# The gate's product with s and its sum with x on GpSimd instead of VectorE, in an eight-core recurrent layer

**Profile.** One profiled execution on the slowest core, in us unless ns is written; L12 is line 12 of the kernel. 1 busy time (PEld: TensorE's weight loads), 2 busy tenths in 40 slices (PEclk: granted clock), 3 DMA queues, 4 the chain that ended last, 5 costly groups with the idle time before them and its releaser, 6 DMA issues.

```text
span 1636.4 us, 48424 instructions; the slowest of 8 cores (1628.2 to 1636.4 us)
## 1 busy us (share of the span) xinstructions
PE 1387.0 (85%) x18298; PEld 951.5 (58%) x18298; DVE 676.0 (41%) x1094; ACT 1336.0 (82%) x1965; POOL 245.0 (15%) x429
## 2 busy tenths in 40 slices
PE   2796897898999989999997777779999999999951
PEld 1453555555555555555554444447888888888731
DVE  2454222222222231212221000002489999999976
ACT  2185776898999989999999999995778888888852
POOL 3333100000000000000000000000243443425340
PEclk9998999999999999999999999999999999999985
DMA  8423640100100310000000000001022433333243
GB/s 207 125 91 97 105 88 15 41 15 21 34 22 21 58 36 21 15 15 20 23 15 15 15 8 9 15 9 59 1 79 80 131 101 117 117 117 118 88 131 117
DMA packets 55181, 98.71 MB, mean 60 GB/s; under 512 B 3632, under 2 KB 36656, under 8 KB 54576
## 3 DMA queue, kind: packets, MB, share of 16 engines
q1 hardware_dynamic: 52800, 84.47, 16.7%
q0 software_dynamic: 2160, 11.14, 4.3%
HBM read 73.18 MB, written 33.55 MB: 65 GB/s over the span
## 4 chain that ended last, share of the span: by engine, by line
PE 55%; ACT 13%; DVE 12%; issue 9%; DVEq 8%; DMA 2%; POOL 0%; ACTq 0%; SPq 0%; POOLq 0%
PE PS L692 16%; PE PS L708 14%; ACT PB L880 9%; PE PS L675 9%; PE PS L746 5%; PE PS L732 5%; PE PS L667 4%; DVEq L1197 2%; DVE AVS L1118 2%; DMA XT<-x 2%; DVEq L1223 1%; DVE TY L1235 1%; ACT TY L983 1%; DVEq L1234 1%; PE PS L758 1%
## 5 line engine op out<-in xcount | busy, mean ns | idle before, releaser
L880 ACT ACTIVATE PB<-PS 128x1024 bf16<-128x1024 f32 (+2 forms) x1024 | 912.9, 1101 | 95.8 <-PE PS L692 82.3
L692 PE MATMUL PS<-QT,KT 64*128 64x256 bf16 x3632 | 342.3, 274 | 65.0 <-ACT PB L880 57.4
L708 PE MATMUL PS<-VB,PB 128*128 128x66 bf16 x7264 | 322.7, 194 | 23.5 <-DVE AVS L1118 22.3
L708 PEld LDWEIGHTS PS<-VB,PB 128*128 128x128 bf16 x7264 | 257.7, 98 | 143.0 <-issue 140.7
L692 PEld LDWEIGHTS PS<-QT,KT 64*128 64x128 bf16 x3632 | 137.0, 94 | 239.3 <-issue 212.6
L675 PE MATMUL PS<-XB,WP 128*128 128x512 bf16 (+2 forms) x800 | 224.1, 379 | 25.7 <-DVE VB L1112 14.7
L1118 DVE COPY AVS<-PS 128x264 f32<-128x264 f32 x128 | 55.1, 431 | 402.0 <-PE PS L708 400.8
L746 PE MATMUL PS<-H,W 128*128 128x256 bf16 x1536 | 189.3, 279 | 21.0 <-ACT H L925 19.8
L732 PE MATMUL PS<-XB,W 128*128 128x256 bf16 x1536 | 204.5, 272 | 0.0
L746 PEld LDWEIGHTS PS<-H,W 128*128 128x128 bf16 x1536 | 150.9, 100 | 49.2 <-issue 26.6
L732 PEld LDWEIGHTS PS<-XB,W 128*128 128x128 bf16 x1536 | 148.9, 98 | 16.9
(11 more groups left out here) (112 smaller groups left out, 1372.8 us busy)
## 6 DMA issues: line engine op xcount, KB each, us to landing
XT<-x SPq DMA_DIRECT2D x32, 512.0 KB, 5.1
s_s<-SST SPq DMA_DIRECT2D x64, 256.0 KB, 2.2
XF<-x SPq DMA_DIRECT2D x32, 512.0 KB, 4.4
SF<-s_s SPq DMA_DIRECT2D x32, 512.0 KB, 5.5
out<-Y SPq DMA_DIRECT2D x32, 512.0 KB, 6.3
WP<-wp POOLq DMA_DIRECT2D x8, 768.0 KB, 10.0
W<-w POOLq DMA_DIRECT2D x1, 2048.0 KB, 23.2
W<-w POOLq DMA_DIRECT2D x1, 1024.0 KB, 29.2
```

Of the source, the lines that this page charges most:

```text
L692: i = TE.matmul(PS[:, 1024 * P.slot[g] + 256 * b:1024 * P.slot[g] + 256 * (b + 1)], k_at(p, nt, nt + 1)[hh * 64:(hh + 1) * 64, :], q[hh * ...
L708: i = TE.matmul(BANK[6][:, (2 * j + hh) * VW:(2 * j + hh + 1) * VW], PB[g % NPB][:, b * 256 + j * 128:b * 256 + (j + 1) * 128], v_at(p, nt ...
L880: SE.activation(out=PB[g % NPB][:, 256 * lo:256 * hi], in_=PS[:, 1024 * P.slot[g] + 256 * lo:1024 * P.slot[g] + 256 * hi], func=AF.Exp, bi ...
```

**Starting point.**

- time, median of 3 runs: 1636.31 us (1635.04 to 1637.81)
- the profiled execution's own time: 1637.9 us
- its span on the slowest core: 1636.4 us
- spans of the eight cores: 1628.2 to 1636.4 us
- TensorE matmul busy: 1387.0 us (85%)
- ScalarE busy: 1336.0 us (82%)
- VectorE busy: 676.0 us (41%)
- GpSimd busy: 245.0 us (15%)

**Reference program.**

```python
def reference(x, W_kqv, cn_w1..cn_b4, gc_w1..gc_b3, adaptive_range):   # x: 8 x 4096 x 1024
    xn = layernorm(x)
    s = attention(xn, W_kqv)              # 16 heads, ALiBi bias, softmax
    gf = global_net(xn.mean(axis=1))      # three small layers, sigmoid
    out = xn
    for _ in range(3):
        tf = coupling_net(out)            # 1024 -> 1024 -> 512 -> 256 -> 1, GELU, sigmoid
        coupling = 0.1 + adaptive_range * (0.7 * gf + 0.3 * tf - 0.5) * 2.0
        out = out + coupling * twist(out)   # twist permutes four quarters, with signs
    g = silu(out)
    return x + s * g
```

**Change tried.** In `gate`, VectorE keeps only (TY + 1) * Y. GpSimd multiplies it with SF (into SF) and adds XF (into Y), in a new function `gate_out`. Its list is reordered into the same loop of rounds: the two `gate_out` of group k-3 come ahead of the tiny operations of group k-1 (now `gate_lines`). The next tanh into TY waits for GpSimd's product (`gSG`), the stores and loads of SyncE for GpSimd's sum (`gOut`). The two drains between VectorE's operations go with them.

```diff
@@ sp_program
                 if e >= 1:
-                    SY.wait_ge(vG, t - 1)
+                    SY.wait_ge(gOut, t - 1)
@@ gp_program
-        steps = 0
-        GP.wait_ge(vGF, 2)
-        for e in range(NE):
+        def gate_lines(e):
...
+        def gate_out(t):
+            k = t % 2
+            GP.wait_ge(vG, t + 1)
+            GP.wait_ge(sSF[k], 16 * (t // 2 + 1))
+            GP.tensor_tensor(out=SF[k][:], in0=TY[:], in1=SF[k][:], op=AOP.mult).then_inc(gSG, 1)
+            GP.wait_ge(gSG, t + 1)
+            GP.tensor_tensor(out=Y[k][:], in0=SF[k][:], in1=XF[k][:], op=AOP.add).then_inc(gOut, 1)
+
+        GP.wait_ge(vGF, 2)
+        for k in range(NE + 3):
+            if k >= 3:
+                gate_out(2 * (k - 3))
+                gate_out(2 * (k - 3) + 1)
+            if 1 <= k <= NE:
+                gate_lines(k - 1)
@@ act_program, tanh_y
             if t >= 1:
-                SE.wait_ge(vG, t)
+                SE.wait_ge(gSG, t)
@@ dve_program, gate
             VE.wait_ge(aTY, t + 1)
-            VE.scalar_tensor_tensor(out=TY[:], in0=TY[:], scalar=1.0, in1=Y[k][:], op0=AOP.add, op1=AOP.mult)
-            VE.wait_ge(sSF[k], 16 * (t // 2 + 1))
-            VE.drain()
-            VE.tensor_tensor(out=TY[:], in0=TY[:], in1=SF[k][:], op=AOP.mult)
-            VE.drain()
-            VE.tensor_tensor(out=Y[k][:], in0=TY[:], in1=XF[k][:], op=AOP.add).then_inc(vG, 1)
+            VE.scalar_tensor_tensor(out=TY[:], in0=TY[:], scalar=1.0, in1=Y[k][:], op0=AOP.add,
+                                    op1=AOP.mult).then_inc(vG, 1)
```

More of the change, by code:

```diff
@@ L386, in build_program @@
     sXF, sSF = [sem(f"sXF{i}") for i in range(2)], [sem(f"sSF{i}") for i in range(2)]
-    vY, aTY, vG = sem("vY"), sem("aTY"), sem("vG")
+    vY, aTY, vG, gSG, gOut = sem("vY"), sem("aTY"), sem("vG"), sem("gSG"), sem("gOut")
     sOut = [sem(f"sOut{i}") for i in range(2)]
@@ L593, in gp_program @@
                              op0=AOP.mult, op1=AOP.add).then_inc(gStep, 1)
-            GP.wait_ge(gStep, steps + 1)
+            GP.wait_ge(gStep, 7 * e + 1)
             GP.tensor_tensor(out=m2, in0=cpl[:, 0:2], in1=cpl[:, 2:4], op=AOP.mult)
             GP.tensor_tensor(out=b2, in0=cpl[:, 0:2], in1=cpl[:, 2:4], op=AOP.add).then_inc(gStep, 1)
-            GP.wait_ge(gStep, steps + 2)
+            GP.wait_ge(gStep, 7 * e + 2)
             GP.tensor_scalar(out=a2, in0=m2, scalar1=-1.0, scalar2=1.0, op0=AOP.mult, op1=AOP.add).then_inc(gStep, 1)
-            GP.wait_ge(gStep, steps + 3)
+            GP.wait_ge(gStep, 7 * e + 3)
             GP.tensor_tensor(out=s2, in0=a2, in1=b2, op=AOP.add)
@@ L604, in gp_program @@
             GP.tensor_tensor(out=z1[:, 2:4], in0=a2, in1=rc, op=AOP.mult).then_inc(gStep, 1)
-            GP.wait_ge(gStep, steps + 4)
+            GP.wait_ge(gStep, 7 * e + 4)
             GP.tensor_scalar(out=z0[:, 4:6], in0=z0[:, 2:4], scalar1=-1.0, scalar2=0.0, op0=AOP.mult, op1=AOP.add)
@@ L611, in gp_program @@
             GP.tensor_tensor(out=z1[:, 6:8], in0=d2, in1=nm, op=AOP.mult).then_inc(gStep, 1)
-            GP.wait_ge(gStep, steps + 5)
+            GP.wait_ge(gStep, 7 * e + 5)
             GP.tensor_scalar(out=z1[:, 8:10], in0=z0[:, 6:8], scalar1=-1.0, scalar2=0.0,
                              op0=AOP.mult, op1=AOP.add).then_inc(gStep, 1)
-            GP.wait_ge(gStep, steps + 6)
+            GP.wait_ge(gStep, 7 * e + 6)
             GP.tensor_scalar(out=gtmp[:], in0=z1, scalar1=cab[:, 1:2], scalar2=0.0,
                              op0=AOP.mult, op1=AOP.add).then_inc(gStep, 1)
-            GP.wait_ge(gStep, steps + 7)
+            GP.wait_ge(gStep, 7 * e + 7)
             GP.tensor_tensor(out=z0, in0=z0, in1=gtmp[:], op=AOP.add)
@@ L621, in gp_program @@
                              op0=AOP.mult, op1=AOP.add).then_inc(gLin, 1)
-            steps += 7
+        def gate_out(t):
[12 more added lines that the diff above has]
+                gate_lines(k - 1)
     def pe_program():
```

**Outcome.** The edit cost 2.7% of the run time.

With the product and the sum on GpSimd the kernel takes 1678.9 us (median of 4 runs, 1677.02 to 1680.37), against 1635.67 us before in the same comparison: a ratio of 1.0266, with a 95% interval of 1.0248 to 1.0283. The change makes the kernel 2.7% slower, some 43 us. In some executions one die ran slower, at a lower granted clock (0.83 against 0.97 in one of them); the ratios leave these out, the medians do not.

The account below looks back on a forecast made before the run. TensorE, busy 28.16 of 28.44 us a round, was taken to bound the kernel, VectorE close behind. Thirteen rounds 2 us longer (26 us) plus 6 us of tail on 1636 gave 1668 us, between 1640 and 1692.

Parts of the forecast that it names:

- That VectorE would be held as GpSimd was seen to be held: In the pipelined rounds, VectorE's two-input operations stand still while a large GpSimd operation runs, as GpSimd's 128x2 operations did (1.17 to 1.19 us).
- The price of GpSimd's operation: GpSimd's two-input pass over 128x1024 in the gate: 2.4 us, twice its one-input 1.20 us; four a round are 9.6 us.
- VectorE's need per round: In a full round VectorE needs 26.20 - 4.9 + 9.6 us, less 0.8, plus 0.3: 30.4 us, 2 us above the round.
- hand-overs: Term in VectorE's need per round: some 0.3 us added.
- allowance for one-input operations: Term in VectorE's need per round: about 0.8 us of GpSimd's time falls under one-input operations and is subtracted.
- The tail: After 1550 us, past the full rounds, the moved operations are in the chain itself: some 6 us more.
- The other side, 1632 us if VectorE did not wait: VectorE's 4.9 us fall away, TensorE regains 0.28 us in each of thirteen rounds: about 1632 us; chance of faster 0.16.

**Why the direction and the mechanism were right, and what was mis-sized.**

**The main cause.** The kernel is slower because VectorE stands still while GpSimd reads its tiles. In one round of the changed kernel four groups of VectorE's unchanged operations are stretched: two scalings of the couplings, on 128x256, from 0.41 to 1.58 and to 2.45 us; a product of couplings, on 128x256, from 0.42 to 2.55; and a pair of products on 128x1024, which make the next cycle's input, from 2.36 to 4.33 us; together 7.3 us. What the change takes off VectorE is 5.2 us a round, some 2.6 us a tile: from the start of (TY + 1) * Y to that of VectorE's next other work it was 3.75 us and is 1.14. The difference is 2.1 us; VectorE's wait for ScalarE grows by 0.3 us (1.12 us for the coupling's tanh, where it was 0.8 us for that of the gate); and the round went from 28.44 to 30.87 us, by 2.4. Over thirteen rounds, 2.2 us each in the mean, it is 28.9 us. Two runs bear the cause out from both sides. With the whole gate on VectorE and unused reads on GpSimd beside it, the kernel took 1742.1 us, 107 us more than before. With every wait of the changed kernel and fills that read nothing, longer than the operations that they stood for, it took 1634.1 us, and its rounds 28.02 us. For the operations with two inputs, 4.1 of the 7.3 us, this shows that it is GpSimd's reads that hold them: beside fills they take their times of before. The scalings of the couplings, 3.2 of the 7.3 us, were held by fills as well, so for them it is shown that GpSimd's work holds them, not that its reads do.

The Trainium skill (SBUF — State Buffer, Who interferes with whom) states that a VectorE instruction with two SBUF inputs contends with a GpSimd instruction that reads SBUF, not with one that only writes it, and that the one that starts later is held. The traces here agree on both halves: the products that make the next cycle's input take 2.13 us on average in place of 1.22 beside reads, 1.22 us beside fills.

**That VectorE would be held as GpSimd was seen to be held: right.** The trace before showed only GpSimd's tiny operations waiting (1.17 us in place of 0.19). That VectorE waits in its turn was inferred from it, and held.

**The price of GpSimd's operation: right.** Twice the one-input pass, 2.4 us, was estimated; the two operations took 2.37 and 2.35 us. The Trainium skill (GPSIMD Engine Reference, Elementwise — side-by-side cycle accounting) gives 4497 ns for 2048 elements, by which it would be an estimated 2.25 us; the measurement lies nearer to twice the one-input row.

**VectorE's need per round: right in sum, by two terms that were off against each other.** The prediction let VectorE lose 9.1 us a round (9.6 less 0.8 under one-input operations, plus 0.3 of hand-overs). It lost 7.3 of the 9.5 us for which GpSimd's four operations run in a round: 0.9 us of one product fall where VectorE waits for ScalarE anyway, some 0.8 us are won back at the ends of the four held groups, each of which is done sooner after GpSimd's operation than its own time alone (0.14 to 0.28 us for the operations of some 0.41 us), and the rest falls in gaps between VectorE's operations. The allowance for one-input operations was misplaced, though, since those that scale the couplings were held too. On the other side, the prediction counted all of VectorE's idle 2.24 us in the round as room. Only 0.8 us of it was a wait for another engine; the rest is the gaps between dependent operations, which stay. So 30.4 us was forecast and the mean is 30.77, and thirteen rounds gave 28.9 us in place of 26.

**The tail: mis-sized.** 6 us were forecast for the stretch after the last full round; on the slowest core it grew by 10.0 us, on the median of the eight cores by 11.9. At the end the gate is the chain itself. The chain that ended last, after (its last piece lies at GpSimd's last sum, 1673.57 to 1675.91 us):

```profile
1664.97 2.35 POOL SF L625
...
1667.40 1.06 ACT TY L996
...
1668.57 2.32 DVE TY L1245
...
1671.08 2.35 POOL SF L625
...
1673.54 2.37 POOLq L1266
```

From VectorE's (TY + 1) * Y of the first gate to that of the second it is 5.0 us, as before (5.1): the tanh between them now waits for one operation of GpSimd, where it waited for two of VectorE. The second gate of the pair pays twice: in its own operation on VectorE (2.32 us where it was 1.23, held by GpSimd's sum of the first), and for GpSimd's product and sum (4.8 us, where VectorE's took 2.5). The pair takes 12.4 us where it took 8.9, and the pair before it the same, so the two make 7 of the 10 us: some 2.2 us by standing still, the rest by the longer way. Latency does count here. How the other 3 us divide is not shown; the tails with fills in place of GpSimd's operations, 82.0 us with 1.95 us for each and 89.1 with 2.85, against 83.3 before and 95.1 after (medians of the cores), only say that the longer way, less what VectorE is rid of, is at most 6 of the 12 us there.

**The other side, 1632 us if VectorE did not wait: the case did not come, and its size was off too.** With GpSimd's part cut to 2 of 1024 columns the kernel took 1618.5 us. The rounds gave 0.52 us each, where 0.28 us was counted from TensorE's idle time in one round that was 0.1 us faster than the mean, and TensorE's own busy time fell by 0.1 us, to 28.03; and the tail gave 11 us, which the forecast for this side left out.

**What to carry to other kernels.**

Before moving a VectorE operation to GpSimd, compare what leaves VectorE with the time for which GpSimd's version reads SBUF (the on-chip memory of the tiles) beside VectorE's other work, not with GpSimd's idle time: here 5.2 us a round left and VectorE lost 7.3 us in stretched operations elsewhere. The sign in the trace before is an operation of the idle engine that takes several times its usual time and ends with one of the other; here the price seen in one direction held in both. A wait that grew after such a move says little by itself about its cause: run the same waits with operations that read nothing, and the same operations with no waits.

**What the runs showed of the hardware that was not expected.**

- GpSimd's fills, which read nothing, left VectorE's two-input operations untouched (1222 ns) and yet held a one-input operation: the scaling of the couplings on 128x256 f32 took 0.86 us on average beside two fills, against 0.41 before, and beside three fills once 1.76 us, until 0.15 us after the third ended. The Trainium skill (SBUF — State Buffer, Who interferes with whom) names such scalings among the operations that can enter a mode with both ports, in which they contend with GpSimd; that this one was in such a mode no row here shows.
- GpSimd fills 128x1024 in 0.95 us, undisturbed, whether f32 or bf16, against 1.20 us for its one-input pass and 2.35 us for two inputs.
- With fills in place of GpSimd's two operations, so that VectorE was rid of 5.2 us a round and not held by reads, TensorE was busy every one of the 28.04 us of a round: the 0.5 us that a round lost before came by way of VectorE, although its idle time in that round was 2.24 us.
